# Later degrees, chunk 3 in pieces, chain steps among layer 1's sums, and norms by chunk in a four-layer graph kernel

## The diff under test

VectorE takes degrees 1 and 2 behind the transposes of one more piece. Chunk 3's counts and sums run in columns 0 to 255, 256 to 383 and 384 to 511, where they ran in 0 to 383 and 384 to 511. Chain steps 6 and 7 come before the second half of chunk 2, steps 9 to 15 stand elsewhere among layer 0's and layer 1's work, and GpSimd builds two diagonals later. In layer 3's end, squares and roots go by chunk, the series has fewer terms, a first logarithm stands ahead of layer 3's sums, and GpSimd adds the residual of chunks 0 and 1.

```diff
+LARGE = 0.0625
+SERIES = (0.33333322, 0.20001726, 0.14203678, 0.12626238)
...
 # GpSimd
-            def norm_root(h):
-                pool.wait_ge(n2_ready, h + 1)
-                cs = chunk(2 * h, 2)
-                nc.gpsimd.tensor_tensor(nroot[:, cs], n2[:, cs], power[:, 1, 0:2 * NR], ALU.pow
+            def norm_root(e):
+                pool.wait_ge(n2_ready, e + 1)
+                nc.gpsimd.tensor_tensor(nroot[:, chunk(e)], n2[:, chunk(e)], power[:, 1, 0:NR], ALU.pow
                                         ).then_inc(nroot_ready, 1)
+            def add_projected(e):
+                pool.wait_ge(projected, e + 1)
+                if e == 0:
+                    pool.wait_ge(xb_ready, 3 * NE)
+                nc.gpsimd.tensor_tensor(t[:, chunk(e)], t[:, chunk(e)], XB[:, chunk(e)], ALU.add).then_inc(added, 1)
...
+            pool.wait_ge(parts_ready, parts_count(1, 3))
             diagonals(2)
             diagonals(3)
...
-            for h in range(2):
-                norm_root(h)
-            for e in (0, 1, 3, 2):
+            for e in range(NE):
+                norm_root(e)
+            for e in range(2):
+                add_projected(e)
+            for e in LAST_ORDER:
                 var_root(3, e)
 # ScalarE
+            def first_log():
+                act.wait_ge(power_ready, 1)
+                nc.scalar.activation(xs[:, 5:6], power[:, 1, 0:1], ACT.Ln)
...
             take_step(5)
-            take_xt(1, 0)
+            take_step(6)
+            take_step(7)
             take_counts(2)
             take_spread(2)
             take_sum(0, 2)
-            take_step(6)
-            take_step(7)
+            take_xt(1, 0)
+            take_step(8)
             take_hidden(0)
-            take_step(8)
+            square_relu(2)
             take_step(9)
-            square_relu(2)
             take_step(10)
             take_counts(3)
+            take_spread(3)
             take_sum(0, 3)
-            take_spread(3)
             squares0(2)
             take_step(11)
             take_xt(1, 1)
             square_relu(3)
+            take_step(12)
             take_hidden(1)
-            take_step(12)
             squares0(3)
             take_xt(1, 2)
             take_step(13)
             take_hidden(2)
             take_step(14)
-            take_step(15)
             take_sum(1, 0)
             take_xt(1, 3)
             take_sum(1, 1)
             take_hidden(3)
             squares(1, 0)
+            take_step(15)
             take_sum(1, 2)
...
             norm_tanh(3)
+            first_log()
             take_sum(3, 0)
...
             squares(3, 0)
+            project(2)
             squares(3, 1)
-            project(2)
             squares(3, 3)
 # VectorE
-            def norm_in(h):
+            def norm_in(e):
+                dve.wait_ge(sq_ready, e + 1)
+                nc.vector.tensor_reduce(n2[:, chunk(e)], v[:, chunk(e), 0:D], AX_X, ALU.add).then_inc(n2_ready, 1)
+
+            def series_in(h):
                 cs = chunk(2 * h, 2)
-                p, g = series[:, cs], large[:, cs]
-                dve.wait_ge(sq_ready, 2 * h + 2)
-                nc.vector.tensor_reduce(n2[:, cs], v[:, cs, 0:D], AX_X, ALU.add).then_inc(n2_ready, 1)
-                dve.wait_ge(n2_ready, h + 1)
-                step(nc.vector.tensor_scalar(n2c[:, cs], n2[:, cs], 1.0, None, ALU.min))
-                step(nc.vector.tensor_scalar(p, n2c[:, cs], 1.0 / 13, None, ALU.mult))
-                for odd in (11, 9, 7, 5, 3):
-                    step(nc.vector.scalar_tensor_tensor(p, p, 1.0 / odd, n2c[:, cs], ALU.add, ALU.mult))
-                step(nc.vector.tensor_scalar(g, n2c[:, cs], 0.0625, None, ALU.is_ge))
+                p, m, g, s = series[:, cs], n2c[:, cs], large[:, cs], small[:, cs]
+                dve.wait_ge(n2_ready, 2 * h + 2)
+                nc.vector.tensor_scalar(g, n2[:, cs], LARGE, None, ALU.is_ge)
+                nc.vector.tensor_scalar(s, n2[:, cs], LARGE, 1.0, ALU.is_ge, ALU.subtract)
+                nc.vector.tensor_scalar(m, n2[:, cs], 1.0, None, ALU.min)
+                step(nc.vector.tensor_scalar(p, n2[:, cs], 1.0, SERIES[3], ALU.min, ALU.mult))
+                for k in (2, 1, 0):
+                    step(nc.vector.scalar_tensor_tensor(p, p, SERIES[k], m, ALU.add, ALU.mult))
+                step(nc.vector.scalar_tensor_tensor(p, p, 1.0, s, ALU.add, ALU.mult))
...
             transposes(8)
-            take_degrees(1)
             transposes(9)
             row_variance(0)
+            take_degrees(1)
+            transposes(10)
             add_own_part(1)
             relu0(1)
+            transposes(11)
             row_mean(1)
-            transposes(10)
+            transposes(12)
             row_squares(1)
-            transposes(11)
-            transposes(12)
+            transposes(13)
             take_degrees(2)
             row_variance(1)
-            transposes(13)
             add_own_part(2)
...
             relu0(3)
+            mean0(3)
             normalise(0, 2)
-            mean0(3)
...
             norm_in(0)
+            norm_in(1)
+            series_in(0)
             log_in(0)
             log_map(0)
-            norm_in(1)
+            norm_in(2)
+            norm_in(3)
+            series_in(1)
             log_in(1)
-            add_projected(0)
-            add_projected(1)
             log_map(1)
+            project_last(3)
             variance(3, 0)
+            add_projected(2)
             variance(3, 1)
-            project_last()
-            add_projected(2)
             variance(3, 3)
 # TensorE
-            sum_cols(1, 0, 2)
-            chain(2)
+            sum_cols(1, 0, 2, lambda: chain(2))
...
-            sum_cols(2, 0, 2)
-            chain(5)
-            transpose_x(1, 0)
+            sum_cols(2, 0, 2, lambda: chain(5))
+            chain(6)
+            chain(7)
             pe.wait_ge(transposed, 12)
             counts(2, second)
             sum_cols(2, 2, 4, lambda: spread(2))
             degrees(2)
-            chain(6)
             dense(0, 2)
-            chain(7)
             sums(1, 0, range(0, 1))
+            transpose_x(1, 0)
+            chain(8)
             hidden(0)
-            chain(8)
-            chain(9)
             e = NE - 1
+            pe.wait_ge(transposed, NB - 2)
+            counts(e, first)
+            pe.wait_ge(sum_taken, e)
+            sum_cols(e, 0, 2, lambda: chain(9))
             pe.wait_ge(transposed, NB - 1)
-            counts(e, most)
-            pe.wait_ge(sum_taken, e)
-            sum_cols(e, 0, 3)
+            counts(e, third)
+            sum_cols(e, 2, 3)
             chain(10)
             pe.wait_ge(transposed, NB)
             counts(e, rest)
             sum_cols(e, 3, 4)
+            spread(e)
+            sums(1, 0, range(1, 2))
             degrees(e)
-            spread(e)
             chain(11)
             dense(0, e)
             transpose_x(1, 1)
-            sums(1, 0, range(1, 2))
+            sums(1, 1, range(0, 1))
+            chain(12)
             hidden(1)
-            chain(12)
-            sums(1, 1, range(0, 2))
+            chain(13)
+            sums(1, 1, range(1, 2))
             transpose_x(1, 2)
-            chain(13)
             sums(1, 0, range(2, 3))
             hidden(2)
+            sums(1, 1, range(2, 3))
             chain(14)
-            sums(1, 1, range(2, 3))
-            chain(15)
             sums(1, 0, late)
...
             dense(1, 0)
-            sums(1, 2, every)
+            sums(1, 2, range(0, 2))
+            chain(15)
+            sums(1, 2, range(2, 4))
...
-            for g in range(2):
+            for g in range(NE - 1):
                 for e in every:
                     sums(3, e, range(g, g + 1))
-            sums(3, 0, range(2, 3))
-            sums(3, 1, range(2, 3))
             sums(3, 0, late)
             sums(3, 1, late)
-            sums(3, 2, range(2, 3))
             dense(3, 0)
             dense(3, 1)
             sums(3, 2, late)
-            sums(3, 3, range(2, 4))
+            sums(3, 3, late)
```

More of the change, by code:

```diff
@@ L33 @@
 NBLOCKS = 16
+LARGE = 0.0625
+SERIES = (0.33333322, 0.20001726, 0.14203678, 0.12626238)
+LAST_ORDER = (0, 1, 3, 2)
 CCOLS = {"ident": P, "paired": P, "own": QD, "base": NBLOCKS * QD, "spread": P, "count": NQ * QD, "each": 1}
@@ L102, in gnn_kernel @@
         large = sb("large", [P, NB], F32)
+        small = sb("small", [P, NB], F32)
         nroot = sb("nroot", [P, NB], F32)
@@ L180, in gnn_kernel @@
         projected = sem("projected")
+        added = sem("added")
         power_ready = sem("power_ready")
@@ L197, in finished @@
         def finished(l, e):
-            return NE * l + ((0, 1, 3, 2)[e] if l == 3 else e)
+            return NE * l + (LAST_ORDER.index(e) if l == 3 else e)
         def rooted(l, e):
@@ L481, in squares @@
             def squares(l, e):
-                act.wait_ge(dense_taken, finished(l, e) + 1)
+                if l == 3 and e < 2:
```

(27 more changed lines are left out.)

## The program it belongs to

```python
def layer0(X, adj, W, b):
    deg = clip(sum(adj, axis=1) + 1.0, 1.0, None)
    z = concatenate([X, (adj @ X + X) / deg], axis=1) @ W + b
    out = relu(z)
    return out / maximum(norm(out, axis=1), 1e-12)

def layer1(X, t, Wt, B, W1, b1, W2, b2):           # Wt is adj
    h = tanh(concatenate([X, t], axis=1) @ W1 + b1)
    XB = X @ B.T
    return h @ W2 + b2 + Wt @ XB - sum(Wt, axis=1) * XB

def layer2(x, adj, weight, bias):                  # the last 100 neighbours, weighted by halves
    rank = cumsum(adj != 0, axis=1)
    deg = rank[:, -1:]
    k = minimum(deg, 100.0)
    pos = rank - (deg - k)
    w = mask * where(pos > 0, 0.5 ** (k - pos), 0.0)
    return w @ (x @ weight) + bias

def layer3(x, adj, kernel, bias):
    n = clip(norm(x), 0, 10);       p = tanh(n) * x / (n + 1e-8)
    s = adj @ p
    n = clip(norm(s), 0, 0.999);    o = arctanh(n) * s / (n + 1e-8)
    return o @ kernel + bias

for layer in (layer0, layer1, layer2, layer3):
    x = layernorm(x + layer(x, ...))
```

## Baseline

| what | value |
|---|---|
| median time of 3 runs | 163.2 us (161.82 to 163.92) |
| time of the profiled execution | 162.69 us |
| its span in the profile | 160.9 us |
| PE (TensorE matmul) busy | 113.3 us, 70% |
| DVE (VectorE) busy | 97.4 us, 61% |
| ACT (ScalarE) busy | 70.7 us, 44% |
| POOL (GpSimd) busy | 61.7 us, 38% |
| share of the chain that ended last | PE 48%, ACT 13%, DVE 13%, DMA 8%, POOL 8% |

### Its profile

The page is one execution under the profiler, slowest core; times in us unless marked ns, Lnnn a source line. Parts: engine busy times, 40 slices in busy tenths (PEclk is TensorE's granted clock), DMA queues, the critical chain, the costliest instruction groups (busy, mean ns, idle before and its releaser), DMA issues.

```text
span 160.9 us, 3250 instructions
## 1 busy us (share of the span) xinstructions
PE 113.3 (70%) x1312; PEld 68.2 (42%) x1312; DVE 97.4 (61%) x216; ACT 70.7 (44%) x119; POOL 61.7 (38%) x80
## 2 busy tenths in 40 slices
PE   0000259997979449969699999999989899994000
PEld 0000148872745226226433375685447644563000
DVE  0063997999929694984275505246302898757881
ACT  0021222658278615893988952132044221239430
POOL 0000044226534862982325704225302544741290
PEclk9999999996899978999999999999999999999655
DMA  3999999999999990000000000000000000000005
GB/s 97 238 251 284 288 267 339 342 345 352 351 330 353 352 292 15 0 4 6 0 0 4 0 4 0 0 0 4 0 0 0 0 4 0 2 0 0 0 11 120
DMA packets 13950, 18.73 MB, mean 116 GB/s; under 512 B 5360, under 2 KB 5488, under 8 KB 13936
## 3 DMA queue, kind: packets, MB, share of 16 engines
q1 hardware_dynamic: 7584, 9.47, 20.4%
q10 hardware_dynamic: 6352, 9.05, 19.2%
HBM read 18.00 MB, written 0.52 MB: 115 GB/s over the span
## 4 chain that ended last, share of the span: by engine, by line
PE 48%; ACT 13%; DVE 13%; DMA 8%; POOL 8%; ACTq 3%; issue 3%; POOLq 1%; DVEq 0%
PE psS L994 9%; PE psN L934 8%; DMA stage<-adj 8%; PE psC L934 8%; ACT WT L462 7%; PE psS L934 6%; POOL root L338 3%; PE psN L972 3%; ACTq L414 3%; DVE AT L645 2%; PE psH L986 2%; PE psH L1093 2%; PE psH L1094 2%; PE psC L1033 2%; DVE AT L646 1%
## 5 line engine op out<-in xcount | busy, mean ns | idle before, releaser
L462 ACT ACTIVATE WT<-psC 128x1024 int16<-128x1024 f32 x32 | 30.6, 1027 | 9.4 <-PE psC L1038 9.4
L338 POOL TENSOR_TENSOR root<-var,power 128x4 f32<-128x4 f32 (+1 forms) x14 | 16.8, 1208 | 32.5 <-DVE var L721 16.8
L986 PE MATMUL psH<-AT,cb 128*32 128x256 bf16 (+2 forms) x128 | 6.2, 327 | 21.9 <-DVE AT L646 21.9
L645 DVE STREAM_TRANSPOSE AT<-stage 128x1024 bf16<-128x1024 bf16 x10 | 13.1, 1315 | 11.3 <-DMA stage<-adj 11.3
L994 PE MATMUL psS<-AT,XP 128*128 128x256 bf16 (+2 forms) x128 | 19.4, 308 | 0.0
L994 PEld LDWEIGHTS psS<-AT,XP 128*128 128x128 f16 x128 | 12.9, 111 | 5.4 <-issue 1.8
L986 PEld LDWEIGHTS psH<-AT,cb 128*32 128x32 bf16 x128 | 3.0, 108 | 25.0 <-issue 20.8
L646 DVE STREAM_TRANSPOSE AT<-stage 128x1024 bf16<-128x1024 bf16 x10 | 12.7, 1274 | 0.0
L1033 PE MATMUL psC<-later,cb 32*32 32x512 bf16 x256 | 9.7, 391 | 3.8 <-ACT WT L462 3.7
L934 PE MATMUL psN<-AT,XP 128*128 128x512 bf16 x48 | 11.9, 380 | 0.4 <-DVE XP L651 0.4
L351 POOL TENSOR_TENSOR XB<-X,weights 128x256 f32<-128x256 f32 x12 | 9.7, 820 | 5.6 <-DVE X L728 5.6
(11 more groups left out here) (172 smaller groups left out, 231.9 us busy)
## 6 DMA issues: line engine op xcount, KB each, us to landing
stage<-adj SPq DMA_DIRECT2D x20, 256.0 KB, 13.4
stage<-adj ACTq DMA_DIRECT2D x20, 256.0 KB, 12.3
WT<-adj ACTq DMA_DIRECT2D x12, 256.0 KB, 12.4
WT<-adj SPq DMA_DIRECT2D x12, 256.0 KB, 19.1
out<-X SPq DMA_DIRECT2D x6, 64.0 KB, 1.9
weights<-weights_packed SPq DMA_DIRECT2D x1, 353.5 KB, 17.8
cb<-constants_packed ACTq DMA_DIRECT2D x1, 264.2 KB, 13.2
X<-x SPq DMA_DIRECT2D x2, 128.0 KB, 7.3
```

The source lines that it names most:

```text
L338: nc.gpsimd.tensor_tensor(root[:, e, 0:n], var[:, e, 0:n], power[:, 0:n, 0:NR], ALU.pow).then_inc(root_ready, 1)
L462: nc.scalar.activation(WT[:, e, tiles], psC[:, PAIRS * h:PAIRS * (h + 1)], ACT.Relu).then_inc(chain_taken, 1)
L645: nc.vector.transpose(to[:, :, :, :, 0], halves[:, :, 0, :, :, 1])
L986: ins = nc.tensor.matmul(psH[QD * g:QD * (g + 1), cols], one, AT[:, NQ * g + k, e, cols], start=(k == 0), stop=(k == NR - 1))
```

## Timing with the edit

The kernel now needs 4.0% less time.

The changed kernel took 154.81 us (median of 4 runs, 153.9 to 155.3), the kernel before on the same chip 162.51 us (4 runs, 160.44 to 163.92): a ratio of 0.9601, 95% interval 0.9492 to 0.9711. It is faster. Executions of one kernel differ here by up to 7 us, the long ones mostly at a lower mean granted clock of TensorE (0.915 to 0.961 over all runs), so ratios are formed from the faster executions alone and differ from those of the medians (0.953 here), intervals are wide, and small differences are read from stretches of the traces.

What follows compares the result with a forecast made beforehand. No engine was taken as full from 44 to 72 us; VectorE's degree waits held the front, a chain of small operations layer 3's end. 163.2 - 3.5 - 1.5 = 158.2 us, range 154.5 to 161.5.

Steps and rivals of the forecast that it cites:

- Up to 5.1 us off the way to the last transpose: VectorE, 44 to 72 us: transposes of one piece ahead of each degree row remove up to 5.1 us of waits.
- the transfers' half load from 56 to 64 us: Transfers at half load in those 8 us, so the data of the last pieces should be there early.
- 1.5 us from chunk 3 in pieces: Chunk 3's columns summed as pieces arrive: 1.5 us back of the 3.8 us between last transpose and last sum.
- I take 3.5 us of these 6.6 as what reaches layer 1: Front part: of 6.6 us from earlier transposes and chunk 3's sums, 3.5 us expected to reach layer 1.
- The reason given for the discount: Front part: TensorE and ScalarE must do the same work in a shorter stretch, so 3.5 of 6.6 us counts.
- Steps 6 and 7 in ScalarE's idle time: Front part: chain steps 6 and 7 fill ScalarE's idle time, 5.38 of the 8 us from 56 to 64.
- 1.5 us from layer 3's end: Layer 3's end, a chain of small operations: norms by chunk, fewer series steps, early table load; 1.5 us taken.
- the 2 us forecast: Layer 3's end: root, logs and gains of the second half should end some 2 us earlier.
- The strongest way to slower: TensorE waits for degrees behind a 2.6 us transpose pair, once per late chunk: 166.9 us; chance of slower 0.05.

## Review

### Why the prediction was right, and where its terms were off

The forecast of 158.2 us, in a range of 154.5 to 161.5, was right in direction and held the time, 154.81 us beside 162.51. Its reduction of 5.0 us is 2.7 less than that of the medians, but its ratio, 158.2/163.2 = 0.969, lies inside the measured interval (0.9601, 0.9492 to 0.9711). In the traces two effects that its sum did not hold had opposite signs, 1.90 us won and 0.94 us given back, so part of the nearness is luck.

**The main cause.** The gain was made before layer 1's last sums: from chunk 0's spread (the counts that ScalarE writes into `later`) to chunk 3's parts (the split of its normalised rows that layer 1 sums) the changed kernel took 50.23 us instead of 58.29, 8.06 less. A second trace of it, at a mean clock of 0.940 (0.946 in the trace before, 0.959 in the first), took 52.84, 5.45 less. What came later cancelled out: +0.94 us in layer 1, -0.98 us at the end.

The gain has two parts. First, VectorE stood still 0 and 0.89 us for degree rows (0.67 and 2.68 in the second trace), with one more piece turned by then, instead of 2.93 and 2.15: from the first spread to the last transpose the kernel took 34.35 us (36.96 in the second trace) instead of 39.09. With this order alone put into the kernel before, the way to chunk 3's parts was 4.50 us shorter at nearly the same clock (33.35 us to the last transpose, 20.44 behind it), and the kernel took 157.13 us (154.12 to 160.82) beside 161.33 (158.97 to 165.24). Second, from the last transpose to chunk 3's parts it took 15.88 us in both traces instead of 19.20. With all of the change but that order, the way to the parts was 3.59 us shorter (40.19 us to the last transpose, 14.51 behind it, at a mean clock of 0.921), and the kernel took 156.22 us beside 161.33, a ratio of 0.9571 (0.9478 to 0.9664). So each part gains without the other. That they add up is not shown: with the rest in place, the old order of VectorE cost nothing that the times can tell.

**Up to 5.1 us off the way to the last transpose: right.** It was 4.74 us in the two traces (2.13 against the second trace of the changed kernel), and 5.74 with the new order of VectorE alone. Part of the wait was a lower clock. In the kernel before, TensorE stood 3.14 us for the transposes of chunk 2, up to 58.36 us, and the clock was then at its lower level, 1.2 GHz, as the windows of that trace show (busy time by engine, then the granted clock):

```profile
55.00:58.30 3.30, 0.21 (x4) 0.04 (x1) 2.98 (x5) 1.00 (x2) 2.92 (x5) 0.99 1.06 354
58.30:61.70 3.40, 3.34 (x27) 2.01 (x28) 2.35 (x3) 0.61 (x2) 0.89 (x2) 0.51 0.51 155
```

The counts there took 1.05 us where the changed kernel took 0.62, the first eight sums 1.89 where it took 1.05, the spread 0.63 where it took 0.39. From the first of the counts to the degree matmuls it was 4.16 us (58.36 to 62.52) where the changed kernel took 2.98 (56.60 to 59.58), 1.18 more. The Trainium skill, "TensorE: Matmul & The Clock Gate", section "What's actually happening", says that the lower rate is the default and that activity lifts it; this trace agrees: the fall came behind an idle stretch, and the clock was back at 1.00 from 61.70 us, after TensorE had worked for 3.34 us.

The forecast also read the transfers' half load from 56 to 64 us as slack. It is a mean: the load was full up to 58.30 us (1.06), half of it to 61.70 (0.51), and none was left behind that. What it concluded held, as no transpose of the late pieces waited for its data in either trace.

**1.5 us from chunk 3 in pieces: as measured.** From the last transpose to the start of chunk 3's last sum it was 75.38 - 71.54 = 3.84 us before and 69.72 - 67.30 = 2.42 after, 1.42 less. No run isolates the pieces, as chain steps moved with them, so what brought it is not shown.

**"I take 3.5 us of these 6.6 as what reaches layer 1": this term was too small.** Chunk 3's parts were ready at 83.18 instead of 90.74 us, 7.56 us earlier (4.84 in the second trace). In the first trace the two terms came nearly whole, 4.24 us at the last transpose by the trace's time and 1.42 us behind it, and 1.90 us more were won between chunk 3's last sum and its parts, which had not been in the sum at all. The reason given for the discount, the same work in a shorter stretch, did show with the new order of VectorE alone: 5.74 us won, 1.24 us given back behind the last transpose.

The 1.90 us come from GpSimd's diagonals. Before, GpSimd built diagonals 2 and 3, and then products of the rows, just while VectorE normalised and split chunk 3, and these three operations took 1.26, 1.01 and 0.84 us; with GpSimd held back they took 0.43, 0.30 and 0.42. Taking only that hold out of the changed kernel brought 1.25, 1.02 and 0.83 us back and the stretch from the last transpose to the parts from 15.88 to 17.84 us. The Trainium skill, "SBUF — State Buffer", section "Who interferes with whom", says that a VectorE instruction with two SBUF inputs contends with a GpSimd instruction that reads SBUF; the first and the third of these operations have two such inputs, and their durations agree. The second has one, and slowed as well, which that sentence does not cover.

**Yet for that collision alone no gain was shown.** With GpSimd held back in the kernel before and nothing else, the kernel took 162.98 us beside 162.32 (ratio 1.0112, 0.9807 to 1.0418). The parts came earlier against the last transpose by 1.43 us, but TensorE came out of chain step 15 only after them and summed them 2.54 us later. Moving step 15 into layer 1's sums opened that place; it cost TensorE 0.61 us there (from 90.63 us), part of the 0.94 us given back between the parts and layer 2, which the forecast had not counted.

**Steps 6 and 7 in ScalarE's idle time: no gain was shown.** Put back behind chunk 2's sums, they left the kernel at 152.39 us beside 161.33, a ratio of 0.9468 (0.94 to 0.9537), where the changed kernel had 0.9601 (0.9492 to 0.9711). ScalarE was idle there, but TensorE takes its work in order. Counted from chunk 0's spread, VectorE came for the degrees of chunk 2 after 26.0 us in both kernels; TensorE reached them after 26.63 us with the two steps ahead of them, and after 24.46 with the steps back. Whether the early steps cost time stays open, since the intervals overlap.

**1.5 us from layer 3's end: 0.98.** The gains of the second half ended 13.53 us after layer 3's last parts instead of 15.22, 1.69 us earlier, close to the 2 us forecast. But the first of the last four roots began only 0.77 us earlier (14.86 instead of 15.63 us behind the parts), because VectorE now projects chunk 3, 0.88 us in two operations, ahead of the first variance. All traces agree on the gain: from the last parts to the end it was 23.49 to 23.54 us with layer 3's end of before and 22.52 to 22.57 with the new one. The four roots took 4.06 us as against 4.19, as forecast.

**The strongest way to slower did not happen.** TensorE was to wait for degrees behind a transpose pair. In the first trace degrees 1 were taken without a wait of VectorE (0.67 us in the second), and for chunk 2's it was VectorE that waited, 0.89 us, and not TensorE.

### What to carry to other kernels

When an engine with a backlog waits for a small result, put the taking of it one large piece later: in the kernel before, that alone made the way to chunk 3's parts 4.50 us shorter. But do not add up gains from single edits: beside the rest of the change, the same edit showed no gain in time. Look at what shares the queue before filling an idle engine: chain steps that suit ScalarE's gap sit in TensorE's order too, ahead of what VectorE needs. And price a collision by the wait behind it: removing the same 2 us of slower VectorE work won nothing that shows while TensorE was late for other reasons, and 1.2 us of the stretches once it was not.

### What the runs showed of the hardware

Beside GpSimd, VectorE's smallest operations grew about fourfold, its operations of 128x256 2.0 to 3.4 times (the three that normalise and split chunk 3, 0.30 to 0.43 us alone). In the changed kernel, two GpSimd adds of 128x256 ran from 142.01 to 143.42 us, and two VectorE operations of 128x8 beside them took 0.61 and 0.69 us, where the same two took 0.17 and 0.16 us some 4 us earlier, without GpSimd. The timeline of the changed kernel:

```profile
142.01 1.41 POOL L370 TENSOR_TENSOR t<-t,XB 128x256 f32<-128x256 f32 x2
142.15 0.61 DVE L801 SCALAR_TENSOR_TENSOR norm<-nroot,large 128x8 f32<-128x8 f32 x1 [0.17 <-POOL nroot L363]
...
142.75 0.69 DVE L804 TENSOR_SCALAR inv<-nroot 128x8 f32<-128x8 f32 x1
```

The second has one input tensor, and it ended 0.02 us after the second add.

The clock also fell where TensorE had had no long idle stretch. In the second trace of the changed kernel it was 0.52 from 38 to 45 us; before that TensorE was busy 1.20 of 2 us, with waits of 0.80 us and, at 38.07, of 0.29 us for ScalarE. In the first trace it fell at the same place, to 0.62 from 38 to 39 us, behind waits of 0.70 and 0.29 us. Windows of the second trace, busy time by engine, then the granted clock:

```profile
36.00:38.00 2.00, 1.20 (x22) 0.65 (x21) 2.00 (x3) 1.63 (x2) 2.00 (x4) 1.00 1.05 343
38.00:45.00 7.00, 6.71 (x90) 3.16 (x82) 6.86 (x11) 3.98 (x5) 3.94 (x6) 0.52 1.06 350
```
